# Cross-attention and FFN, two layers: the split of the row maxima in two operations, layer 1's output projection as one matmul

## The edit

The array of maxima holds all three parts in fp32. The first part is the upper half (16 bits) of the maximum itself, read in place as bf16 with a step of two; one subtraction leaves the rest, whose upper half is the second part, and a second subtraction leaves the third. The two rounding operations, the bf16 array and the array of the rest are gone, and so is the split's wait for the transpose of the pair before. The transpose reads the upper halves of the fp32 array, with a step of two. In layer 1 the output projection is one matmul with the whole 128 x 128 weight in place of two on its 64 x 64 blocks; in layer 0 it stays two.

```diff
--- before.py
+++ after.py
@@ -133,9 +133,7 @@
         q_rest = sb("q_rest", [P, RING, T])
         k_rest = sb("k_rest", [P, RING, T])
         rot = sb("rot", [P, 4, T])
-        row_max = sb("row_max", [P, RING, HPP, 2])
-        max_parts = sb("max_parts", [P, 2, PARTS, HPP], bf16)
-        max_rest = sb("max_rest", [P, 2, HPP])
+        row_max = sb("row_max", [P, RING, 2, PARTS, HPP])
         max_rows = sb("max_rows", [PARTS * HPP, 2, P], bf16)
         heads_sb = sb("heads_sb", [P, 2 * T])
         rcp = sb("rcp", [P, HPP, 2])
@@ -236,6 +234,10 @@
         CHUNK = 4
         chunk_xn = [xn[:, 0, :], xn[:, 1, :], side[:, 0, :], side[:, 1, :]]
 
+        def upper(part):
+
+            return part.bitcast(bf16)[:, 1::2]
+
         def bank_of(pair, h):
 
             return score_bank[(HPP * pair[1] + h) % SCORE_BANKS]
@@ -502,7 +504,7 @@
                 if not active(pair):
                     return
                 wait_apart(e, job_wait(s, l, "B", "back", pair, "read"))
-                for here in (slice(0, CH), slice(CH, P)):
+                for here in (slice(0, CH), slice(CH, P)) if l == 0 else (slice(0, P),):
                     last = nc.tensor.matmul(job_bank["B"][here, 0:T], w[here, WO, here], mixed_in[here, :],
                                             start=True, stop=True)
                 last.then_inc(s["B_filled"], 1)
@@ -524,7 +526,8 @@
                     return
                 wait_apart(e, (s[f"{b}_read"], job_order(l, b, f"max{half}", pair)),
                         (s[f"max_parts{half}"], num(pair) + 1))
-                nc.tensor.transpose(max_bank[b], max_parts[:, half, :, :].rearrange("p n h -> p (n h)"),
+                nc.tensor.transpose(max_bank[b],
+                                    upper(row_max[:, pair[1], half, :, :].rearrange("p n h -> p (n h)")),
                                     ident16[:, :]).then_inc(s[f"{b}_filled"], 1)
 
             def turn_heads(pair):
@@ -988,19 +991,11 @@
 
             if not active(pair):
                 return
-            src = row_max[:, pair[1], half * HEADS:(half + 1) * HEADS, :].rearrange("p h b -> p (h b)")
-            step, done = s[f"max_step{half}"], num(pair) * PARTS
-            parts, rest = max_parts[:, half, :, :], max_rest[:, half, :]
-
-            wait_apart(e, (s["maxed"], num(pair) * HPP + HEADS * (half + 1)),
-                       job_wait(s, l, *(("A", "max0"), ("B", "max1"))[half], at(pair, -1), "filled"))
-            engine.tensor_scalar(parts[:, 0, :], src, 1.0, None, ALU.mult).then_inc(step, 1)
-            e.wait_ge(step, done + 1)
-            engine.tensor_tensor(rest, src, parts[:, 0, :], ALU.subtract).then_inc(step, 1)
-            wait_apart(e, (step, done + 2))
-            engine.tensor_scalar(parts[:, 1, :], rest, 1.0, None, ALU.mult).then_inc(step, 1)
-            e.wait_ge(step, done + 3)
-            engine.tensor_tensor(parts[:, 2, :], rest, parts[:, 1, :],
+            parts, step = row_max[:, pair[1], half, :, :], s[f"max_step{half}"]
+            wait_apart(e, (s["maxed"], num(pair) * HPP + HEADS * (half + 1)))
+            engine.tensor_tensor(parts[:, 1, :], parts[:, 0, :], upper(parts[:, 0, :]), ALU.subtract).then_inc(step, 1)
+            wait_apart(e, (step, num(pair) + 1))
+            engine.tensor_tensor(parts[:, 2, :], parts[:, 1, :], upper(parts[:, 1, :]),
                                  ALU.subtract).then_inc(s[f"max_parts{half}"], 1)
 
 
@@ -1133,7 +1128,7 @@
 
                     wait_job(e, s, l, *(("A", "max0"), ("B", "max1"))[h // HEADS], at(pair, -RING), "filled")
                 e.wait_ge(s["scored"], num(pair) * HPP + h + 1)
-                nc.vector.tensor_reduce(row_max[:, pair[1], h, :],
+                nc.vector.tensor_reduce(row_max[:, pair[1], h // HEADS, 0, h % HEADS * 2:h % HEADS * 2 + 2],
                                         bank_of(pair, h)[:, 0:2 * win].rearrange("p (b k) -> p b k", b=2),
                                         AX.X, ALU.max).then_inc(s["maxed"], 1)
```

## What the kernel has to compute

```python
x = x + xattn0(layernorm(x), ctx)   # 8 heads of 8 channels, keys within 64 positions only,
                                    # relu(o @ w_out) * ctx, then a channel mix w_ct
x = x + ffn0(layernorm(x))          # 256x256 ternary weight, scaled, tanh and clip of the row norm
x = x + xattn1(layernorm(x), ctx)   # queries from x, keys and values from ctx, rotary embedding:
    # scores = einsum('bhtc,bhsc->bhts', q, k) / sqrt(8); p = softmax(scores)
    # out = einsum('bhts,bhsc->bhtc', p, v); return Wo @ out + bo
x = x + ffn1(layernorm(x))          # 256 -> 1024 -> 256, 4-bit weights and a low-rank part, relu
```

## The kernel as it stood

| what | value |
|---|---|
| median of 3 runs | 1358.02 us (1356.0 to 1359.34) |
| the profiled execution | 1357.87 us, span 1356.1 us |
| TensorE (PE) busy | 1272.2 us, 94% of the span |
| VectorE (DVE) busy | 930.4 us, 69% |
| ScalarE (ACT) busy | 854.8 us, 63% |
| GpSimd (POOL) busy | 709.6 us, 52% |
| PE / DVE busy, 250 to 350 us (layer 0) | 96.23 / 83.43 of 100 us |
| PE / DVE busy, 850 to 950 us (layer 1) | 99.25 / 85.73 of 100 us |
| mean granted TensorE clock | 0.982 of full speed |

### Its profile

How to read it: one execution, slowest core, us unless ns; L and a number is a source line. 1 busy time by engine, 2 the same in 40 slices (tenths; PEclk the granted TensorE clock), 3 DMA queues, 4 the chain that set the end, 5 groups by cost and what they waited for, 6 DMA issues and landing times.

```text
span 1356.1 us, 36204 instructions
## 1 busy us (share of the span) xinstructions
PE 1272.2 (94%) x11164; PEld 833.3 (61%) x11164; DVE 930.4 (69%) x2052; ACT 854.8 (63%) x1849; POOL 709.6 (52%) x1297
## 2 busy tenths in 40 slices
PE   6999999999999997768999999999999989999998
PEld 3666666666666665544555556666666546666665
DVE  6888888888888874649899978888888852111110
ACT  2566666666667675556788878888888772222111
POOL 4577778777777865046555645556555410100000
PEclk9999999999999998987999989999999999999999
DMA  8554454444445440024344444444444400000000
GB/s 207 119 131 110 107 114 114 105 109 113 111 109 117 91 96 7 12 63 92 86 104 106 94 88 98 100 104 108 95 100 104 102 3 1 31 16 15 15 15 31
DMA packets 90487, 113.35 MB, mean 84 GB/s; under 512 B 13971, under 2 KB 80275, under 8 KB 82739
## 3 DMA queue, kind: packets, MB, share of 16 engines
q1 hardware_dynamic: 89216, 111.25, 35.2%
q10 hardware_dynamic: 1206, 1.29, 0.3%
HBM read 18.66 MB, written 4.19 MB: 17 GB/s over the span
## 4 chain that ended last, share of the span: by engine, by line
PE 75%; DVE 10%; issue 4%; POOL 4%; DMA 3%; ACT 3%; SPq 1%; POOLq 0%; DVEq 0%; ACTq 0%
PE bank L475 14%; PE bank L435 13%; PE bank L451 12%; PE bank L696 8%; PE bank L687 8%; PE bank L433 6%; PE bank L487 3%; DVE row_max L1136 3%; PE bank L506 2%; PE bank L538 2%; PE bank L527 2%; PE bank L516 2%; DMA Ks<-Ks 1%; PE bank L549 1%; PE bank L645 1%
## 5 line engine op out<-in xcount | busy, mean ns | idle before, releaser
L1136 DVE TENSOR_REDUCE row_max<-bank 128x2 f32<-128x384 f32 (+1 forms) x1024 | 594.4, 616 | 106.8 <-PE bank L435 102.9
L732 ACT ACTIVATE probs<-bank 128x384 f32<-128x384 f32 (+1 forms) x1024 | 539.5, 542 | 173.4 <-PE bank L451 160.3
L435 PE MATMUL bank<-Ks,Qs 96*128 96x192 bf16 (+1 forms) x2048 | 372.9, 264 | 11.3 <-DMA Ks<-Ks 6.2
L451 PE MATMUL bank<-Qs,Ks 128*128 128x192 bf16 (+1 forms) x2048 | 366.4, 260 | 13.7 <-ACT probs L732 12.4
L1360 POOL TENSOR_SCALAR_AFFINE_SELECT probs<-probs 128x256 f32<-128x256 f32 (+1 forms) x512 | 259.2, 530 | 112.4 <-ACT probs L732 91.9
L435 PEld LDWEIGHTS bank<-Ks,Qs 96*128 96x128 bf16 x2048 | 185.6, 99 | 126.8 <-DVE row_max L1136 43.1
L475 PE MATMUL bank<-probs,V 128*32 128x192 f32 (+1 forms) x4096 | 248.4, 360 | 5.4 <-POOL probs L1360 3.8
L451 PEld LDWEIGHTS bank<-Qs,Ks 128*128 128x128 bf16 x2048 | 185.7, 98 | 48.2 <-ACT probs L732 34.5
L433 PE MATMUL bank<-band,ident 128*128 128x384 bf16 x512 | 168.7, 330 | 2.5 <-DMA Ks<-Ks 2.0
L475 PEld LDWEIGHTS bank<-probs,V 128*32 128x32 f32 x4096 | 107.4, 109 | 84.4 <-issue 37.8
L1297 DVE TENSOR_TENSOR X<-bank,X 128x256 f32 (+1 forms) x32 | 13.6, 424 | 185.6 <-PE bank L696 185.6
(11 more groups left out here) (118 smaller groups left out, 1670.6 us busy)
## 6 DMA issues: line engine op xcount, KB each, us to landing
Ks<-Ks SPq DMA_DIRECT2D x64, 576.0 KB
Qs<-Qs SPq DMA_DIRECT2D x128, 192.0 KB
Qs<-Qp SPq DMA_DIRECT2D x192, 64.0 KB
Ks<-Kp SPq DMA_DIRECT2D x192, 64.0 KB
X<-in_x SPq DMA_DIRECT2D x4, 1024.0 KB, 13.4
side<-in_ctx_crossed SPq DMA_DIRECT2D x32, 128.0 KB, 2.1
side<-in_ctx SPq DMA_DIRECT2D x32, 128.0 KB, 2.1
out<-X SPq DMA_DIRECT2D x8, 512.0 KB, 3.0
```

What stands on the lines that cost most here:

```text
L435: last = nc.tensor.matmul(dst[:, blk * win:(blk + 1) * win], Qs[0:SHIFT_ROW, pair[1], h, blk * P:(blk + 1) * P], Ks[0:SHIFT_ROW, pair[1], ...
L451: last = nc.tensor.matmul(dst[:, blk * win:(blk + 1) * win], Ks[:, pair[1], h, blk * P:(blk + 1) * P], Qs[:, pair[1], h, start(blk):start( ...
L732: nc.scalar.activation(probs[:, h % 8, 0:2 * win], exp_bank[h % 2][:, 0:2 * win], ACT.Exp, scale=SCALE).then_inc(s["exped"], 1)
L1136: nc.vector.tensor_reduce(row_max[:, pair[1], h, :], bank_of(pair, h)[:, 0:2 * win].rearrange("p (b k) -> p b k", b=2), AX.X, ALU.max).the ...
```

## A guess before measuring

The prediction took TensorE to bound both attention layers where the change acts. It summed 12 us from layer 0's split wait and 4 from layer 1's output projection to 16 us, from 1358 to 1342 us, range 1334 to 1353.

## On the chip

Run time went down by 1.7%.

The changed kernel takes 1334.15 us (median of 4 runs, 1332.8 to 1335.98) against 1358.43 us before: a ratio of 0.9825, 95% interval 0.9806 to 0.9844, or 24 us less. The forecast was 1342 us with a range from 1334 to 1353. Its direction holds; the gain is half as large again as the 16 us of its sum, and the time lies at the lower edge of the range.

What follows compares the result with a forecast made beforehand.

Steps and rivals of the forecast that it cites:

- What bounds the kernel: Both attention layers: TensorE is the limit; in layer 0 nearly all its matmul wait, 9.4 us in 20 waits, is for the split.
- The size in layer 0: Layer 0, wait for the maxima's split: nearly vanishes, 32 pairs times 0.47 us is 15 us, counted as 12.
- The shortened split: VectorE, layer 0: two operations with one hand-over, estimated at 0.5 to 0.6 us against 1.24, about 0.65 us earlier.
- waits that would return: Layer 0: part of the 15 us returns as waits for maxima or exponentials, so 12 us is counted.
- the failed step: Layer 1, maxima's split on GpSimd: TensorE hardly waits for it, so shortening it brings nothing.
- The size of the whole projection: Layer 1 output projection on TensorE: 0.59 us falls to 0.43, 0.16 a pair, 5 us over 32 pairs, counted as 4.
- The strided reads: TensorE's weight load read with step two: lies 64 times under other work, counted as nothing.
- The feared 0.3 us: Transposes on TensorE: the strided read makes each of 64 dearer by 0.3 us or more, 19 us in all.
- its case of a slower kernel: Dearer transposes and longer VectorE subtractions keep the wait: 19 us against 4 gained, about 1373 us; chance of slower 0.05.

## Looking back

### Why the prediction was right in direction and on layer 0, and short on layer 1

**What bounds the kernel: right.** The prediction named TensorE as the bound engine and, as the main thing to gain, its wait once a pair in layer 0 for the four-operation split of the maxima on VectorE. The main cause of the measured outcome is that this wait goes. The first feed-forward starts at 519.6 us instead of 533.8, which is 14.2 of the 24 us, and the 9.4 us of wait between 150 and 450 us are down to none. Two experiments show that it is the end of the chain that counts and not VectorE's load. With three operations that nobody reads put back behind the split, VectorE was busier than in the kernel before (84.8 against 83.4 of 100 us) and the kernel took 1335.4 us. And the kernel before with its four operations untouched, but the transpose and K's projection one head later on TensorE, took 44.60 us for three pairs of layer 0, where the kernel before took 46.53 and the changed one 44.99; in all it ran 1340.3 us.

**The size in layer 0: nearly right, in part by luck.** The shortened split was put at 0.5 to 0.6 us; half 1's, the one that is waited for, takes 0.87 on average (0.84 in one pair, with a second subtraction of 0.42 us), and still ends just in time. The gain was worked out as 32 times the mean wait of 0.47 us, 15 us, and cut to 12 for waits that would return. Measured 14.2, 0.51 us a pair over the steady part. Read from start to start over 20 pairs (150 to 450 us), though, half 1's transpose comes 0.46 us sooner behind the matmul ahead of it (0.25 us against 0.71), and half 0's, which the prediction left out, 0.18 us (0.26 against 0.44, listed as no wait in either kernel). So about 0.13 us of 0.64 a pair did return, 0.08 of it as TensorE's waits for GpSimd's masks, and what was left out and what came back nearly cancelled. What holds half 0's transpose was not tried: the split it reads had ended 1.7 us earlier, and with the load put back on VectorE the distance was 0.31 us. That waits can return was no empty fear: with the transpose alone moved one head later, 7.2 us of wait for the shared PSUM bank took the place of 9.4, and the kernel fell by only 4 us, to 1352.7.

**Layer 1, the failed step: "GpSimd does the split and TensorE hardly waits for it; shortening it brings nothing."** In late pairs of layer 1 the profile of the kernel before lists no wait, but there was one. K's projection on TensorE releases ScalarE and GpSimd for K's rotation; GpSimd then splits Q and, behind it, half 0 of the maxima, 5.3 us in which it waits for no other engine; TensorE needs the end of that ahead of head 12, and from there it is 7.2 us of its own work to the next K projection. With the 2.4 us from K's projection to GpSimd's start and 0.14 us from the end of the split to the transpose, this loop makes 15.04 us, the length of a late pair. In the changed kernel the split ends 0.45 us ahead of the transpose and TensorE sets the pace. The Trainium skill, Perfetto Trace Analysis, section on the Tensor Engine Instruction, states that the end of a matmul in a profile is an estimate computed from its size and not observed. The trace agrees: score matmuls of layer 1 that start 0.11 us apart are drawn 0.27 us long, and behind them a stand (TensorE starting nothing) of 0.16 us was not listed as a wait. It can be read from start to start: 0.47 us from the last pair of score matmuls to the transpose, against 0.31 where nothing is awaited.

| a late pair of layer 1 | output projection in blocks | whole |
|---|---|---|
| four-operation split behind Q's | 15.06 us | 15.06 us |
| two-operation split | 14.93 us | 14.68 us |
| four-operation split ahead of Q's | not run | 14.68 us |

Without the shorter (or earlier) split the whole projection is worth nothing in these pairs, since it lies inside the stretch in which GpSimd's part of the loop runs; with it, it is worth 0.25 us a pair. With the old split back in layer 1 alone the kernel took 1340.95 us, with the split of half 0 moved ahead of Q's as well 1334.6.

**The size of the whole projection: too small.** The prediction took 0.59 us less 0.43, 0.16 us a pair, from the starts of the matmul itself and of the next one. The 0.09 us that TensorE stands ahead of the first block matmul belong to it as well; with the blocks put back the late pairs took 0.25 us more and the kernel 1340.0 us. On the other hand it does not count in all 32 pairs, as was assumed: seven early pairs of layer 1 took 15.47 us with the whole projection and 15.54 with the blocks, and the whole one mostly lengthened TensorE's waits for VectorE's maxima (3.8 us against 1.8 in 115 us). That VectorE, 94% busy there, sets their pace is not shown: with GpSimd's split of half 0 moved ahead of Q's they took 15.33 us.

**The rest of the 10.6 us of layer 1** is TensorE's clock. 3.0 us in the tenth pair and 1.4 in the second are stretches at 1.2 GHz behind a wait for ScalarE in the kernel before, which the changed kernel passed at 2.4 GHz with the same waits of 2.6 and 1.8 us. The 1.4 us came with the old split behind Q's in layer 1 in each of four profiles and in none of the four without it; why was not tried. The 3.0 us follow no edit: the tenth pair took between 17.8 and 20.8 us in eight profiles, with either split, so that this part of the difference between two single profiles may be chance; the medians differ by 24 us, the two profiled spans by 25. What the seventeen late pairs save is 6.2 us; the early ones bring 0.6, and at the layer's end 0.6 is lost again.

**The strided reads: right to count nothing.** The feared 0.3 us for each transpose did not come (there are 128 of them, not the 64 that the prediction counted, so that its case of a slower kernel was priced at half): 48 columns read with step two load in 0.101 us against 0.099, and a late pair with packed parts and one with strided ones both take 14.68 us. On GpSimd a subtraction with a strided operand takes 0.215 us, one with a packed operand 0.218. On VectorE in layer 0 the first subtraction takes 0.28 us on average as before (0.27), the second 0.29 where it was 0.19; why was not tried, and it did not bring the wait back.

### What to carry to other kernels

Even on an engine that is 94% busy, look for a wait that recurs in each iteration, and ask whether the waiting instruction, together with the next user of its buffer, can stand later: that gave layer 0 at least what shortening the chain gave. Read waits on TensorE from start to start, since the drawn ends of its matmuls can hide a stand of 0.16 us. Before a saving on the busiest engine is multiplied by its count, find the loop that sets the period: work inside a stretch that is filled while another engine finishes saves nothing until that engine is quicker.

### What the runs showed of the hardware

Two fp32 matmuls of 64 x 256 on two diagonal 64 x 64 blocks overlap, and still took TensorE 0.68 us of its stream in layer 1, where one of 128 x 256 with half of its weights zero took 0.43: 0.16 us more between the first and the next work, and 0.09 ahead. The number of blocks is not what costs. In layer 0 of the kernel before, two such blocks of the output projection and two of the channel mix run together:

```profile
299.26 0.43 PE L506 MATMUL bank<-mixed_in,att_w 64*64 64x256 f32 x2
299.27 0.43 PE L496 MATMUL bank<-rot,att_w 64*64 64x256 f32 x2
299.53 0.38 PE L506 MATMUL bank<-mixed_in,att_w 64*64 64x256 f32 x2
299.54 0.38 PE L496 MATMUL bank<-rot,att_w 64*64 64x256 f32 x2
299.85 0.34 PE L433 MATMUL bank<-band,ident 128*128 128x384 bf16 x1
```

All four are through in the same 0.59 us (299.26 to 299.85) as two in layer 1. The Trainium skill, TensorE: Matmul & The Clock Gate, Part 3, gives the span of packed matmuls as one matmul and about 4 ns for each further one; the trace agrees in kind, with starts 7 ns apart. The records show each fp32 matmul as two passes: with 64 x 64 weights 0.27 and 0.31 us from start to the next start, with 128 x 128 weights 0.22 and 0.22. Why the smaller ones are slower was not tried.

TensorE's clock fell to 0.50 of full behind a stand of 2.6 us in some profiles, the kernel before among them, and stayed at 1.00 in others with the same stand, the changed kernel among them; its tenth pair of layer 1 was 3.0 us shorter.
